# Vision tower layer on eight cores: one-column bias products, no fillers between the value tiles, norm vectors by products, eight expert loads without a wait

## The chip, the cores and the metric

One Trainium2 chip, eight cores, one launch. Every core runs the same program on its own two images of 49 tokens and reads its own copy of all weights. The metric is the device time of the slowest core in microseconds (us).

## The reference, cut to what matters

```python
x = patches @ W_patch + b_patch + pos_embed            # 98 tokens a core, 128 wide
coords = x @ W_coord + b_coord
spinor = x @ W_spinor + b_spinor                       # 4 wide
K0 = jnp.sum(spinor * spinor, axis=-1)
x_enh = (coords @ W_embed + b_embed) * K0[..., None] + x
h = (norm(x_enh) * ln_gamma + ln_beta) @ W_out + b_out
...
attn = einsum(Q, K) * decay                            # 8 heads of 16, no softmax
out = einsum(attn, V)
out = (out - mean) / sqrt(var + eps) * gn_w + gn_b     # mean and var per image and head
h = h + out
...
for e in range(64):                                    # and 2 shared experts
    routed = routed + silu(x @ Wg[e]) * (x @ Wu[e]) @ Wd[e] * gate[:, e:e+1]
h = h + shared + routed + layernorm(h)
```

## The kernel before, in words

The 98 tokens of a core lie along the free dimension and the 128 features on the partitions. All is float32; a product of TensorE takes two passes, and each pass is a record of its own. A short front comes first (patch embedding, the first norm, attention, the group norm, the router), then 66 experts (two shared, 64 routed), each with gate, up and down matrices of 128 x 128. Experts run in 15 units of mostly five (`SIZES`); the down products of a unit follow four units behind its gate and up (`LAG`). `product` splits a product into two halves of 64 output columns that the array runs side by side. The last two units are written by token, and VectorE copies the result to `out_sb`.

What sets the order:

- SP's queue carries the large loads: three parts of patches and patch weights (`in_embed`, L260), the second part of `mats` (L261: the attention matrices and the router, 226 KB), then 32 loads of experts (L267; the first has four experts, each other has two, 384 KB). Load 0 goes out once the second part of the patches has landed (L262). Loads 0 to 11 follow without a wait; from load 12 on (`PACED_FROM`) load i waits until load i - 4 (`AHEAD`) has landed. All weights have their own place in `raw_w`, so no load waits for a buffer.
- ScalarE's queue carries the first part of `mats`, `coord`, and, behind its copy `w_man`, the two vectors of the group norm (L345), each element to a partition of its own.
- TensorE's order is written out by hand. `keep_clock` (L610) puts in products of ones whose result nobody reads ("fillers", 128 columns in bf16, counts in `FILL`). L629 and L635 sum a constant column (`W_out` times `ln_beta`, plus `b_out`), repeated over 96 columns; only column 0 is read (L455). L637 adds the spinor's bias over all 98 tokens ahead of L645. Then the scores (L694), five fillers, four tiles of values (L707) with one filler between each two, sums for the group norm (L711, L716), and `h_gn` times the centring matrix (L719, L720), for which GpSimd makes `h_gn` (L314) once `gn_cols` has landed.
- ScalarE scales the values into `v_pairs` (L376) and then loads the table for logarithm and exponential (L379). VectorE makes `decay_all` (L503) and the four `attn` tiles (L508).
- After unit 2's third expert a product spreads the gates (L779) for VectorE's transposes (L586).

Of the kernel before, what the change touches and what calls it, by code (L numbers as in the profile page):

```python
# [49 lines left out]
PACED_FROM, AHEAD = 12, 4  # L50
# [10 lines left out]
FILL = dict(start=38, constants=2, v0=2, hsq=1, scores=5, av=1, stats=8, groups=18, att=5, norm=1)  # L61
# [21 lines left out]
def build(nc, embed_d, mats_d, gn_d, coord_d, spare_d, experts_d, out):  # L83
    with ExitStack() as ctx:
# [3 lines left out]
        def sem(name):  # L88
            return ctx.enter_context(nc.semaphore(name))
# [4 lines left out]
        coord = sb("coord", [DIM, W_ONES.stop])  # L94

# [23 lines left out]
        gn_cols = sb("gn_cols", [DIM, 2])  # L119
        key_sq = sb("key_sq", [DIM, 1])  # L120
# [78 lines left out]
        a_man_w, a_cog, a_spin, a_man, a_esq, a_sd0, a_hsq, a_sd1, a_own, a_k, a_key, a_v = (  # L199
            sem(f"a_{n}") for n in ("man_w", "cog", "spin", "man", "esq", "sd0", "hsq", "sd1", "own", "k", "key", "v"))  # L200
# [3 lines left out]
        v_mask, v_rows = sem("v_mask"), sem("v_rows")  # L204
# [8 lines left out]
        g_spin = sem("g_spin")  # L213
# [42 lines left out]
        def _(sp):  # L256
            for i, loaded in enumerate(in_embed):
                end = E_CHUNK[EMBED_START[i + 1] - 1] if i < len(EMBED_LOADS) - 1 else E_SPIN
                cols = slice(E_CHUNK[EMBED_START[i]].start, end.stop)
                sp.dma_start(embed_in[:, cols], embed_d[:, cols]).then_inc(loaded, 16)  # L260
            sp.dma_start(mats[:, SECOND], mats_d[:, SECOND]).then_inc(in_second, 16)  # L261
            sp.wait_ge(in_embed[1], 16)  # L262
            for i in range(len(LOADS)):
                if i >= PACED_FROM:
                    sp.wait_ge(in_experts[i - AHEAD], 16)
# [7 lines left out]
        def _(pool):  # L273
# [7 lines left out]

            nc.gpsimd.affine_select(out=ident[:], in_=ones.broadcast_to([DIM, DIM]), pattern=[[-1, DIM]],
# [30 lines left out]
            pool.wait_ge(in_gn, 16)  # L313
# [23 lines left out]
        def _(act):  # L337
            act.dma_start(mats[:, FIRST], mats_d[:, FIRST]).then_inc(in_first, 16)
            act.wait_ge(v_rows, 1)
            act.dma_start(coord[0:COORD + 1, :], coord_d).then_inc(in_coord, 16)  # L340
            nc.scalar.preload_act_table_set("sqrt_and_others")  # L341
# [3 lines left out]
            act.dma_start(gn_cols[:], gn_d.rearrange("o k d -> d (o k)"),  # L345
                          allow_slow_non_contiguous=True).then_inc(in_gn, 16)
# [5 lines left out]
            nc.scalar.activation(spin_sq[0:SPINOR, :], ps[0:SPINOR, 3, 0:TOK], ACT.Square).then_inc(a_spin, 1)  # L352
# [13 lines left out]
            for i in range(IMAGES):  # L366
# [7 lines left out]
            act.wait_ge(v_key, 1)  # L374
            act.wait_ge(p_v, 1)
            nc.scalar.activation(v_pairs[:, :, 0::2, :],  # L376
                                 ps[:, 3, 0:DIM].rearrange("p (t j d) -> p t j d", j=TILE_HEADS, d=HD), ACT.Copy,
# [224 lines left out]
        def _(pe):  # L602
# [98 lines left out]
            for t in range(TILES):  # L701
                if t > 0:
                    keep_clock("av", 7)
# [131 lines left out]
```

## Time and profile before

| | us |
|---|---|
| median of 3 runs (lowest to highest) | 64.39 (64.1 to 65.69) |
| the profiled execution | 64.41 |
| its span on the slowest core (6) | 62.2 |
| spans of the other cores | 59.2 to 61.9 |
| TensorE busy on core 6 | 57.3 |

The profile is of one execution, on its slowest core unless a row says otherwise. The span goes from the first to the last instruction; what lies around it belongs to the time as well. Matmuls are pipelined, so their durations overlap: what one costs is read from its start to the start of the next. PEld rows (weight loads) overlap the products. A DMA "lands" when its last part has arrived.

### The profile page before, as it was taken

What the parts mean: (1) busy time and instruction counts of PE and PEld (TensorE: products, weight loads), DVE (VectorE), ACT (ScalarE), POOL (GpSimd) and SP (SyncE); (2) the same over time, 40 slices, a digit from 0 to 9 for tenths busy, and PEclk for the clock granted to TensorE, in tenths of its full rate; (3) what the DMA queues carried; (4) which work ended last, traced back from release to release, by engine and by line L of the source; (5) the groups of instructions that cost most, each with busy time, mean ns of one, the idle gap of its engine ahead of it and who ended that gap; (6) DMA issues with size and microseconds to landing.
All of it is one profiled execution on the core that took longest, in us unless ns stands there. A gap on an engine that the chain in (4) does not pass through costs nothing.

```text
span 62.2 us, 2369 instructions; the slowest of 8 cores (59.2 to 62.2 us)
## 1 busy us (share of the span) xinstructions
PE 57.3 (92%) x1021; PEld 52.1 (84%) x1021; DVE 31.4 (51%) x93; ACT 18.0 (29%) x43; POOL 21.5 (35%) x37
## 2 busy tenths in 40 slices
PE   4999999999998999999998999999889869999950
PEld 4997857988687998979997999999789759999830
DVE  3915033278535245769999084482617531674110
ACT  0610015237944343933330303213030303222000
POOL 5870060000004002055897261733707060653300
PEclk9999999999999999999999999999999999999999
DMA  0696479988989999689999998999999999600001
GB/s 0 124 255 170 135 190 249 261 277 182 275 271 356 373 316 375 194 282 233 243 216 358 302 256 237 265 298 299 292 330 311 325 324 273 252 0 11 0 0 32
DMA packets 5740, 14.22 MB, mean 229 GB/s; under 512 B 887, under 2 KB 1625, under 8 KB 5730
## 3 DMA queue, kind: packets, MB, share of 16 engines
q1 hardware_dynamic: 5296, 13.98, 75.9%
q10 hardware_dynamic: 434, 0.09, 1.0%
q8 instruction: 8, 0.13, 0.8%
q14 instruction: 2, 0.02, 0.1%
HBM read 14.02 MB, written 0.05 MB: 226 GB/s over the span
## 4 chain that ended last, share of the span: by engine, by line
DMA 64%; PE 15%; SPq 15%; issue 1%; DVE 0%
DMA raw_w<-in_experts 56%; SPq L267 14%; PE ps L614 13%; DMA embed_in<-in_embed 7%; PE ps L615 2%; SPq L260 1%; DVE out_sb L599 0%
## 5 line engine op out<-in xcount | busy, mean ns | idle before, releaser
L614 PE MATMUL ps<-x2T,raw_w 128*64 128x98 f32 x248 | 28.8, 249 | 1.4 <-DMA raw_w<-in_experts 1.2
L615 PE MATMUL ps<-x2T,raw_w 128*64 128x98 f32 x248 | 28.9, 249 | 0.0
L614 PEld LDWEIGHTS ps<-x2T,raw_w 128*64 128x64 f32 x248 | 23.2, 136 | 2.6 <-DMA raw_w<-in_experts 1.7
L615 PEld LDWEIGHTS ps<-x2T,raw_w 128*64 128x64 f32 x248 | 23.1, 136 | 0.0
L334 POOL TENSOR_TENSOR gated<-hid,spread 128x490 f32<-128x490 f32 (+2 forms) x14 | 14.4, 1031 | 14.9 <-DVE hid L575 14.8
L615 PE MATMUL ps<-gated,raw_w 128*64 128x98 f32 x124 | 18.0, 247 | 0.0
L614 PE MATMUL ps<-gated,raw_w 128*64 128x98 f32 x124 | 18.0, 247 | 0.0
L575 DVE TENSOR_TENSOR hid<-silu,ps 128x490 f32<-128x490 f32 (+3 forms) x15 | 8.9, 596 | 12.0 <-ACT silu L416 12.0
L416 ACT ACTIVATE silu<-ps 128x490 f32<-128x490 f32 (+2 forms) x14 | 7.4, 531 | 23.2 <-PE ps L615 23.2
L615 PEld LDWEIGHTS ps<-gated,raw_w 128*64 128x64 f32 x124 | 12.9, 137 | 0.0
L614 PEld LDWEIGHTS ps<-gated,raw_w 128*64 128x64 f32 x124 | 12.9, 137 | 0.0
L586 DVE STREAM_TRANSPOSE spread<-ps 128x640 f32<-128x640 f32 (+2 forms) x15 | 11.0, 740 | 0.5 <-PE ps L779 0.5
L610 PE MATMUL ps<-const-bfloat16-1.0 128*128 128x128 bf16 x83 | 8.7, 262 | 0.8 <-PEq L828 0.8
L610 PEld LDWEIGHTS ps<-const-bfloat16-1.0 128*128 128x128 bf16 x83 | 7.1, 121 | 1.4 <-issue 1.0
L314 POOL TENSOR_SCALAR h_gn<-h_scaled,b_full,gn_cols 128x98 f32<-128x98 f32 x1 | 0.8, 777 | 9.4 <-DMA gn_cols<-in_gn 9.4
L329 POOL TENSOR_TENSOR gated<-hid,rstd 128x392 f32<-128x392 f32 x1 | 0.9, 948 | 3.4 <-DVE hid L575 3.4
L614 PE MATMUL ps<-embed_in 128*64 128x98 f32 x12 | 2.1, 306 | 0.0
L615 PE MATMUL ps<-embed_in 128*64 128x98 f32 x12 | 2.1, 305 | 0.0
L341 ACT ACT_TABLE_LOAD x1 | 1.3, 1283 | 2.1 <-DVE coord L428 2.1
L614 PEld LDWEIGHTS ps<-embed_in 128*64 128x64 f32 x12 | 1.4, 170 | 0.5 <-issue 0.4
L318 POOL TENSOR_TENSOR residual<-h2T,x2T 128x98 f32<-128x98 f32 x1 | 0.4, 393 | 4.0 <-DVE x2T L545 4.0
L307 POOL COPY wq_one<-mats 128x64 f32<-128x64 f32 x2 | 0.4, 236 | 3.7 <-DMA mats<-in_mats 3.7
(189 smaller groups left out, 70.2 us busy)
## 6 DMA issues: line engine op xcount, KB each, us to landing
raw_w<-in_experts SPq DMA_DIRECT2D x31, 384.0 KB, 5.7
raw_w<-in_experts SPq DMA_DIRECT2D x1, 768.0 KB, 6.7
embed_in<-in_embed SPq DMA_DIRECT2D x2, 226.0 KB, 4.1
embed_in<-in_embed SPq DMA_DIRECT2D x1, 253.5 KB, 5.7
mats<-in_mats SPq DMA_DIRECT2D x1, 226.0 KB, 5.9
mats<-in_mats ACTq DMA_DIRECT2D x1, 65.0 KB, 3.8
out_t<-out_sb SPq DMA_DIRECT2D x1, 49.0 KB
coord<-in_coord ACTq DMA_DIRECT2D x1, 18.2 KB
```

Source lines behind the costliest of these rows:

```text
L260: sp.dma_start(embed_in[:, cols], embed_d[:, cols]).then_inc(loaded, 16)
L267: sp.dma_start(raw_w[:, es, :], experts_d[:, es, :]).then_inc(in_experts[i], 16)
L314: nc.gpsimd.tensor_scalar(h_gn[:], h_scaled[:], b_full[:], gn_bias, ALU.add, ALU.add).then_inc(g_hgn, 1)
L329: link(nc.gpsimd.tensor_tensor(target, source, rstd2[:].unsqueeze(1).broadcast_to([128, size, TOK]), ALU.mult))
L334: nc.gpsimd.tensor_tensor(target, source, gates, ALU.mult).then_inc(g_gated, 1)
L341: nc.scalar.preload_act_table_set("sqrt_and_others")
L416: nc.scalar.activation(silu[:, n % RING, unit_cols(n)], source, ACT.Silu).then_inc(a_silu, 1)
L575: nc.vector.tensor_tensor(hid[:, n % HID_RING, unit_cols(n)], silu[:, n % RING, unit_cols(n)], ps[:, UP_BANKS[n % RING], unit_cols(n)], AL ...
L586: nc.vector.transpose(spread[:, n % SPREAD_RING, 0:size * DIM], by_token.rearrange("p b e -> p e b").unsqueeze(3) .broadcast_to([128, size ...
L610: mm(ps[:, bank, 384:512], filler, filler, start=True, stop=True)
L614: mm(out_ap[0:COLS], weights[:, 0:COLS], moving, start=start, stop=stop)
L615: return mm(out_ap[COLS:], weights[:, COLS:], moving, start=start, stop=stop)
```

## The change

- L629 and L635 write one column, with two fillers (`pair`) behind the first. L637 becomes a one-column product beside them (into column 1), VectorE copies it to `spin_bias`, and ScalarE adds it as the bias of its square (L352). Fillers: `start` 37 for 38, `constants` 3 for 2.
- SP waits for the second part of the patches before the second part of `mats`, not behind it.
- Only loads 12 to 23 wait; loads 24 to 31 are issued one behind the other.
- The group norm's vectors arrive as one row of `gn` (zeroed by GpSimd), issued early on ScalarE's queue; two products with ones turn them into columns, and VectorE copies those to `gn_cols`.
- Fillers behind the scores: 2 for 5. None between the tiles of values.
- VectorE scales the values into `v_pairs` in place of ScalarE, ahead of the `attn` tiles.
- The product that spreads the gates runs as two halves.

```diff
-PACED_FROM, AHEAD = 12, 4
+PACED, AHEAD = range(12, 24), 4
...
-FILL = dict(start=38, constants=2, v0=2, hsq=1, scores=5, av=1, stats=8, groups=18, att=5, norm=1)
+FILL = dict(start=37, pair=2, constants=3, v0=2, hsq=1, scores=2, stats=8, groups=18, att=5, norm=1)
...
+            sp.wait_ge(in_embed[1], 16)
             sp.dma_start(mats[:, SECOND], mats_d[:, SECOND]).then_inc(in_second, 16)
-            sp.wait_ge(in_embed[1], 16)
             for i in range(len(LOADS)):
-                if i >= PACED_FROM:
+                if i in PACED:
                     sp.wait_ge(in_experts[i - AHEAD], 16)
...
+            nc.gpsimd.memset(gn[:].rearrange("p k d -> p (k d)"), 0.0).then_inc(g_rows, 1)
...
-            pool.wait_ge(in_gn, 16)
+            pool.wait_ge(v_gn, 1)
             nc.gpsimd.tensor_scalar(h_gn[:], h_scaled[:], b_full[:], gn_bias, ALU.add, ALU.add).then_inc(g_hgn, 1)
...
+            act.wait_ge(g_rows, 1)
+            act.dma_start(gn[0:1, :, :], gn_d).then_inc(in_gn, 16)
...
-            act.dma_start(gn_cols[:], gn_d.rearrange("o k d -> d (o k)"),
-                          allow_slow_non_contiguous=True).then_inc(in_gn, 16)
...
-            nc.scalar.activation(spin_sq[0:SPINOR, :], ps[0:SPINOR, 3, 0:TOK], ACT.Square).then_inc(a_spin, 1)
+            act.wait_ge(v_bfull, 2)
+            nc.scalar.activation(spin_sq[0:SPINOR, :], ps[0:SPINOR, 3, 0:TOK], ACT.Square,
+                                 bias=spin_bias[0:SPINOR, :]).then_inc(a_spin, 1)
...
-            act.wait_ge(v_key, 1)
-            act.wait_ge(p_v, 1)
-            nc.scalar.activation(v_pairs[:, :, 0::2, :],
-                                 ps[:, 3, 0:DIM].rearrange("p (t j d) -> p t j d", j=TILE_HEADS, d=HD), ACT.Copy,
-                                 scale=r_key[:]).then_inc(a_v, 1)
...
+            nc.vector.tensor_copy(spin_bias[0:SPINOR, :], ps[0:SPINOR, 6, 1:2]).then_inc(v_bfull, 1)
...
+            dve.wait_ge(v_key, 1)
+            dve.wait_ge(v_pads, 4)
+            dve.wait_ge(p_v, 1)
+            nc.vector.tensor_scalar(v_pairs[:, :, 0::2, :],
+                                    ps[:, 3, 0:DIM].rearrange("p (t j d) -> p t j d", j=TILE_HEADS, d=HD), r_key[:], None,
+                                    ALU.mult).then_inc(v_values, 1)
...
+            dve.wait_ge(p_gn, 1)
+            nc.vector.tensor_copy(gn_cols[:], ps[:, 7, 0:192:96]).then_inc(v_gn, 1)
...
-            both = mats[:, A_LNB].broadcast_to([DIM, 96])
-            mm(ps[:, 6, 0:96], mats[:, A_WOUT], both, start=True, stop=False)
+            mm(ps[:, 6, 0:1], mats[:, A_WOUT], mats[:, A_LNB], start=True, stop=False)
+            keep_clock("pair")
...
-            mm(ps[:, 6, 0:96], coord[:, W_BOUT], coord[:, W_ONES].broadcast_to([DIM, 96]), start=False,
-               stop=True).then_inc(p_bias, 1)
-            mm(ps[0:SPINOR, 3, 0:TOK], coord[:, W_SPIN], coord[:, W_BC].broadcast_to([DIM, TOK]), start=True, stop=False)
+            mm(ps[:, 6, 0:1], coord[:, W_BOUT], coord[:, W_ONES], start=False, stop=True)
+            mm(ps[0:SPINOR, 6, 1:2], coord[:, W_SPIN], coord[:, W_BC], start=True, stop=True).then_inc(p_bias, 1)
...
+            pe.wait_ge(in_gn, 16)
+            for k in range(2):
+                last = mm(ps[:, 7, k * 96:(k + 1) * 96], gn[:, k, :], coord[:, W_ONES].broadcast_to([DIM, 96]), start=True,
+                          stop=True)
+            last.then_inc(p_gn, 1)
             pe.wait_ge(a_own, IMAGES)
-            pe.wait_ge(a_v, 1)
+            pe.wait_ge(v_values, 1)
             for t in range(TILES):
-                if t > 0:
-                    keep_clock("av", 7)
...
+            pe.wait_ge(v_gn, 1)
             keep_clock("stats", 1)
...
-                        mm(ps[:, 2, 256:512], replica[:].rearrange("p j r -> p (j r)"),
-                           gate[:].rearrange("p b e -> p (b e)"), start=True, stop=True).then_inc(p_spread, 1)
+                        product(ps[:, 2, 256:512], replica[:].rearrange("p j r -> p (j r)"),
+                                gate[:].rearrange("p b e -> p (b e)"), True, True).then_inc(p_spread, 1)
```

## Rows read from the trace of the kernel before

**Rows 1.** Spans and clocks of the cores: us, mean granted TensorE clock.

```profile
core 4: 59.2 us, clock 1.000
core 6: 62.2 us, clock 1.000
```

**Rows 2.** Section 4, shares of the chain: core 4 by engine, core 6 by line.

```profile
PE 93%; DVE 1%; ACT 1%; issue 1%; DVEq 0%
...
DMA raw_w<-in_experts 56%; SPq L267 14%; PE ps L614 13%; DMA embed_in<-in_embed 7%; PE ps L615 2%; SPq L260 1%; DVE out_sb L599 0%
```

**Rows 3.** Chain of waits in order of time, core 6: start, duration, what.

```profile
15.33 12.57 DMA raw_w<-in_experts
...
27.92 6.74 DMA raw_w<-in_experts
...
45.30 5.21 DMA raw_w<-in_experts
...
59.98 0.29 DVE out_sb L599
```

**Rows 4.** Busy time by stretch, core 6; last come clock, DMA share, GB/s.

```profile
4.50:8.00 3.50, 3.50 (x32) 2.65 (x29) 0.93 (x5) 0.28 (x1) 0.00 (x0) 1.00 0.59 146
8.00:16.00 8.00, 7.89 (x77) 6.26 (x76) 3.98 (x16) 3.37 (x13) 1.01 (x3) 1.00 0.89 237
16.00:24.00 8.00, 7.66 (x122) 6.65 (x119) 3.44 (x18) 3.57 (x12) 1.17 (x2) 1.00 0.96 328
...
40.00:48.00 8.00, 7.59 (x181) 7.39 (x179) 4.27 (x6) 1.74 (x3) 3.22 (x4) 1.00 0.99 306
```

**Rows 5.** DMA issues, core 6: size of one, us from issue to landing.

```profile
embed_in<-in_embed SPq DMA_DIRECT2D x2, 226.0 KB, 4.1
embed_in<-in_embed SPq DMA_DIRECT2D x1, 253.5 KB, 5.7
mats<-in_mats SPq DMA_DIRECT2D x1, 226.0 KB, 5.9
...
gn_cols<-in_gn ACTq DMA_DIRECT2D x1, 1.0 KB, 10.7
```

**Rows 6.** Timeline of SP's DMA issues, core 6: start, duration, what.

```profile
2.19 0.43 SPq L261 DMA_DIRECT2D mats<-in_mats  x1
...
25.10 1.22 SPq L267 DMA_DIRECT2D raw_w<-in_experts  x2
```

**Rows 7.** Timeline of TensorE, start to 8 us, core 6.

```profile
0.83 4.21 PE L610 MATMUL ps<-const-bfloat16-1.0 128*128 128x128 bf16 x38 [0.83 <-PEq L828]
...
5.83 0.74 PE L629 MATMUL ps<-mats 128*128 128x96 f32 x2
6.50 0.34 PE L614 MATMUL ps<-embed_in 128*64 128x98 f32 x1
...
7.36 0.28 PE L634 MATMUL ps<-coord 128*128 128x1 f32 x2
7.50 0.44 PE L635 MATMUL ps<-coord 128*128 128x96 f32 x2
7.87 0.34 PE L637 MATMUL ps<-coord 128*4 128x98 f32 x2
```

**Rows 8.** Timeline of VectorE and TensorE, 15.9 to 20 us, core 6.

```profile
15.95 0.76 DVE L508 TENSOR_TENSOR attn<-ps,decay_all 128x98 f32<-128x98 f32 x4 [0.32 <-PE ps L694]
...
16.35 0.37 PE L707 MATMUL ps<-attn,v_pairs 49*32 49x49 f32 x8
16.65 0.23 PE L610 MATMUL ps<-const-bfloat16-1.0 128*128 128x128 bf16 x1
16.81 0.37 PE L707 MATMUL ps<-attn,v_pairs 49*32 49x49 f32 x8
...
19.40 0.46 PE L719 MATMUL ps<-h_gn,center 128*128 128x98 f32 x2 [0.25 <-POOL h_gn L314]
```

**Rows 9.** Timeline of TensorE, gate spread, core 6.

```profile
26.81 0.70 PE L779 MATMUL ps<-gate,replica 98*128 98x256 f32 x2
```

More of the change, by code:

```diff
@@ L94, in build @@
         coord = sb("coord", [DIM, W_ONES.stop])
+        gn = sb("gn", [DIM, 2, DIM])
         ident = sb("ident", [DIM, DIM])
@@ L119, in build @@
         gn_cols = sb("gn_cols", [DIM, 2])
+        spin_bias = sb("spin_bias", [DIM, 1])
         key_sq = sb("key_sq", [DIM, 1])
@@ L197, in build @@
         p_gate, p_up, p_down = sem("p_gate"), sem("p_up"), sem("p_down")
-        a_man_w, a_cog, a_spin, a_man, a_esq, a_sd0, a_hsq, a_sd1, a_own, a_k, a_key, a_v = (
-            sem(f"a_{n}") for n in ("man_w", "cog", "spin", "man", "esq", "sd0", "hsq", "sd1", "own", "k", "key", "v"))
+        a_man_w, a_cog, a_spin, a_man, a_esq, a_sd0, a_hsq, a_sd1, a_own, a_k, a_key = (
+            sem(f"a_{n}") for n in ("man_w", "cog", "spin", "man", "esq", "sd0", "hsq", "sd1", "own", "k", "key"))
         a_stats, a_msq, a_lngn, a_rgn, a_norm, a_h2sq, a_ln, a_rstd2, a_exp, a_silu = (
             sem(f"a_{n}") for n in ("stats", "msq", "lngn", "rgn", "norm", "h2sq", "ln", "rstd2", "exp", "silu"))
-        v_mask, v_rows = sem("v_mask"), sem("v_rows")
+        v_values = sem("v_values")
+        v_mask, v_rows, v_gn, p_gn = sem("v_mask"), sem("v_rows"), sem("v_gn"), sem("p_gn")
         v_const, v_same, v_pads, v_center, v_og, v_cgn, v_decay, v_bfull, v_bcen, v_wfull, v_x, v_bent, v_h, v_inv, v_hscaled = (
@@ L212, in build @@
             sem(f"v_{n}") for n in ("first", "max", "gate", "spread", "hid", "summed", "out"))
-        g_spin = sem("g_spin")
+        g_spin, g_rows = sem("g_spin"), sem("g_rows")
         g_sent, g_ident, g_groups, g_replica, g_pads, g_wq, g_bk, g_hgn, g_res, g_gated = (
@@ L519, in _ @@
             dve.wait_ge(v_center, 1)
-            dve.wait_ge(in_gn, 16)
+            dve.wait_ge(v_gn, 1)
             nc.vector.tensor_scalar(center_gn[:], center[:], gn_gain, None, ALU.mult).then_inc(v_cgn, 1)
@@ L644, in _ @@
             pe.wait_ge(v_x, 1)
-            mm(ps[0:SPINOR, 3, 0:TOK], embed_in[:, E_SPIN], xT[:], start=False, stop=True).then_inc(p_spin, 1)
+            mm(ps[0:SPINOR, 3, 0:TOK], embed_in[:, E_SPIN], xT[:], start=True, stop=True).then_inc(p_spin, 1)
             pe.wait_ge(a_man_w, 1)
```

## Prediction

> **What bounds the kernel now.** Spans and clocks come first [rows 1]: eight cores run the same program on their own images, the clock is full on both, and core 6 takes 62.2 us where core 4 takes 59.2. The chain of waits says why [rows 2]: on core 4 it is TensorE for 93% of the span, with no load in it; on core 6 over half of it is `raw_w<-in_experts`, the expert weights. The metric is the slowest core, so the expert stream sets the time.
>
> The chain in order of time shows how [rows 3]. Load 11 is issued at 15.33 and lands at 27.90; its landing lets SP issue load 15, and so on in hops of four loads (`AHEAD`): load 15 at 34.66, load 23 at 45.28, load 27 (experts 56 and 57) at 50.51. From there TensorE runs without a gap until VectorE's copy of the output starts at 59.98, and the span ends at 62.2: 11.7 us lie behind that landing. The 9.5 us of TensorE in it are 10 experts of gate and up and 30 of down, 10 x 4 + 30 x 2 = 100 passes (halves side by side, two passes per float32 product), so two experts (12 passes) take at most 1.1 us, while a paced load arrives every (50.51 - 27.90) / 16 = 1.41 us. TensorE therefore catches up with the stream before load 27. Behind it the small last units carry more downs per expert, and it falls back.
>
> So for core 6: span = landing of load 27 + 11.7. What TensorE saves earlier than that only lengthens its waits for loads.
>
> **TensorE's parts (core 6).** Single columns: the 96-column product L629 starts at 5.83 and the next work at 6.50, so 0.67 us [rows 7]. One column costs 0.14 where the clock is high (L634, 7.36 to 7.50); at the slower pace of this stretch I double it, 0.28, and the two new fillers cost 0.11 each (the start row has 38 in 4.21 us, of which one goes, -0.11). 0.67 becomes 0.50; with the filler gone, -0.28, of which I keep 0.2, since the clock rises about here (the passes get shorter) and earlier passes run slow. L635 goes from 0.37 to 0.14 (-0.23); L637 shrinks likewise: its own 0.34 is near the 0.28 of L634, its start-to-start gap must be near 0.14 then (-0.1); one more filler costs 0.05, half of 0.11 at twice the clock. Front: -0.5. The third part of the patches took 5.7 us to land [rows 5] and was issued one issue of 0.43 before `mats` at 2.19 [rows 6], so it lands at about 7.5. TensorE reaches it behind L637 (7.87), its own work and two fillers, at about 8.3, and now at about 7.8: still behind the landing on core 6. The bias copy `spin_bias` lies on VectorE beside the products of that part.
>
> Scores: three fillers fewer (-0.16), two products with 96 columns more, each at most the 0.46 of L719 [rows 8], so between nothing, where they lie under the wait for the first `attn` tile, and +0.76: I take +0.15, as that wait is there before (VectorE starts its tiles at 15.95, TensorE the values at 16.35). VectorE's copy of the values (ScalarE did the same work) stands ahead of the `attn` tiles; between nothing and one VectorE pass of some 0.3, inside that term. Values: tile to filler is 0.30, filler to tile 0.16 (16.35, 16.65, 16.81), so three fillers give back 0.48; `attn` tiles come every 0.76 / 4 = 0.19 us and keep up. Below, nothing, if the switch from tile to tile costs as much by itself. `h_gn`: TensorE sat 0.25 us idle for it at 19.40; the contiguous row lands early and the wait goes: -0.25. The gate spread as two halves: between 0 and half of its 0.70 [rows 9]; I take 0.15. Sum: -0.5 + 0.15 - 0.48 - 0.25 - 0.15 = about -1.2 on core 6. On core 4, whose end TensorE sets, it is without the 0.25: 59.2 becomes some 58.2. On core 6 this lies beside the stream and is worth nothing.
>
> **The stream's parts.** (1) SP now waits for the second part of the patches before it issues the 226 KB of `mats`. Queued behind that wait are `mats` and all 32 loads. The wait itself was there ahead of load 0, so load 0 moves by at least the 0.43 of an issue [rows 6]. At most the bytes count in full: in 4.5 to 8.0 us the DMA engines were only 59% busy [rows 4], so `mats` then travelled in room that nothing else used, and now it travels ahead of the experts: 231 KB at the 237 GB/s of 8 to 16 us is 0.98. I take +0.5, near the lower end, as the patches ahead of it no longer share the engines with it. GpSimd's `wq_one` and `bk_diag` and through them TensorE's L674 wait for `mats`. The second patches, issued at about 2.19 - 0.86 = 1.3 and on their way for some 4 us [rows 5], land at about 5.5; with the old 5.9 us on top `mats` lands at 11.4 and not at 8.1. If TensorE waits there, its front loses what it gained, which on core 6 costs nothing, as the stream ends last.
>
> (2) The element-wise `gn` transfer goes: 1 KB that took 10.7 us to land, in the midst of the stream [rows 5]. Below, nothing. Above, all that 8 to 16 us (237 GB/s) lacks against 16 to 24 us (328 GB/s): 91 x 8 = 0.73 MB, 2.2 us. I take -0.3: the transfer is tiny, and most of that stretch is the stream's own start. By the Trainium skill (DMA: Bandwidth & Descriptors, Specifications) pieces under 512 B make the DMA engine read, modify and write, which agrees with its slow landing; what it costs its neighbours no row shows.
>
> (3) Loads 24 to 31 without a wait. Load 24 follows load 23 instead of the landing of load 20. What it can give is in the four loads from 45.30 to 50.51, 1.30 us each. Against a gain: the engines were already 99% busy in 40 to 48 us [rows 4]. For one: the rate there was 306 GB/s, and with a deep queue and no issue going on (16 to 24 us) 328. Four loads are 1.57 MB: 4.8 instead of 5.2 us, -0.4. At the best pace in the trace (load 12 is issued, so load 8 has landed, at 25.10 [rows 6]; load 11 lands at 27.90: three loads at 0.93) it would be -1.5. At 8 to 16 us' 237 GB/s, the other deep-queue stretch, 6.6 us: +1.4. I take -0.6.
>
> The Trainium skill (HBM Reference, Bandwidth) puts the share of a core at about 358 GB/s when both cores of a pair stream. The 328 of 16 to 24 us agrees; at 358 the four loads would take 4.4 us, -0.8, and the sum below would be 63.8.
>
> Sum for core 6: +0.5 - 0.3 - 0.6 = -0.4, so load 27 lands at 50.1, the span is 61.8. The profiled run took 64.41 for a span of 62.2, 2.2 around it, and the median of the runs is 64.39, the same. Forecast: 64.0.
>
> **Rivals.**
> B, the tail pays in full (chance 0.2): the eight loads come at 0.93 us. Load 27 gains 1.5, less 0.2 from (1) and (2). Then load 23 decides: 45.28 + 0.2 + 4 x 1.1 + 11.7 = 61.6 at most, about 61.1 if two experts take 1.0: time 63.3. For it: loads land bunched in hops, the sign of a queue that is refilled late. Against: 99% busy engines.
>
> C, the tiny `gn` pieces were what held the stream down (0.13): of the 2.2 us half comes back (-1.1; with +0.5 and -0.6 as above 63.2) or all (62.1); its middle is 62.7. For it: 237 against 328 GB/s just while it was in flight. Against: the engines were not idle then but 89% busy, and the whole of the stream's start lies there too.
>
> D, slower (0.17): a deep queue lets the quick DMA engines run ahead and a load completes only with its slowest part. In the first, unpaced phase a load took 12.57 us to land, where paced ones take 5 to 7 [rows 3]. If loads 24 to 31 go at 237 GB/s (+1.4) and `mats` costs its 0.98 with nothing back from `gn`, the span is 64.6 and the time 66.8; with half of that, 65.6. It decides the sign once load 27 lands later than 50.5, and exceeds 2% from 51.8.
>
> A, the forecast (0.5): the small terms nearly cancel, TensorE's 1.2 us vanish in waits for loads: 63.4 to 64.8.
>
> **Range and chances.** A measurement of this kernel tells about 2% from no change: 63.1 to 65.7. B lies just inside, C mostly below, most of D above. Faster: C and a part of B and of A, 0.24; slower: the greater part of D, 0.13; same 0.63. For 8 in 10 the range goes from just above C's middle, 62.9, to a mild D, 65.3.
>
> **What would show it.** Right: on the slowest cores the chain of waits still goes through `raw_w<-in_experts`, TensorE's waits for loads grow by about 1 us, its expert work starts some 1.2 us sooner, single columns follow in 0.14 us, the values' tiles at 0.30, `h_gn` ends well ahead of its product, the stretch 40 to 48 us stays within 300 to 330 GB/s. Wrong: a chain that is TensorE throughout on the slowest core (then its saving counts in full, towards 62), 8 to 16 us at over 280 GB/s (C), loads 24 to 27 under 1.1 us apart (B) or over 1.5 (D), or `mats` landing so late that TensorE waits at L674 by more than a microsecond.

## The result and the profile after

| | before | after |
|---|---|---|
| median of the runs, us | 64.78 (64.1 to 65.69, 4 runs) | 65.81 (65.23 to 66.69, 4 runs) |
| ratio, 95% interval | | 1.023 (1.016 to 1.031) |
| profiled execution, us | 64.41 | 65.87 |
| span of its slowest core, us | 62.2 (core 6) | 64.1 (core 3) |
| first expert product on the eight cores, us | 20.6 to 22.1 | 20.0 to 21.2 |

The change makes the kernel 2.3% slower. The forecast was 64.0 us, no change, with 62.9 to 65.3 for eight cases in ten; 65.81 lies above it. Here and below a ratio compares the quick executions of each kernel (within 1.5% of its quickest), and a median takes in all of them, those too in which a core's clock fell. Spans and clocks of the changed kernel (answering to [rows 1]):

```profile
core 1: 60.9 us, clock 1.000
...
core 3: 64.1 us, clock 0.973
...
core 5: 64.0 us, clock 0.973
core 6: 64.0 us, clock 1.000
core 7: 61.2 us, clock 1.000
```

Three cores at 64 us set the time, and two of them have lost some clock. The page's shares of the chain that ended last, core 3 (answering to [rows 2]):

```profile
PE 86%; issue 6%; DVE 2%; ACT 1%; DVEq 0%
```

`raw_w<-in_experts`, 56% of that chain before, is gone from it. TensorE is the chain, with 6% "issue": it stood still while the profile shows nothing that it waited for. Where that is, the stretches of core 3 tell (busy columns of PE, PEld, DVE, ACT, POOL, then granted clock, DMA share, GB/s; answering to [rows 4]):

```profile
8.00:16.00 8.00, 7.86 (x77) 6.36 (x75) 4.45 (x19) 3.99 (x12) 1.01 (x3) 1.00 0.96 251
16.00:24.00 8.00, 7.68 (x141) 7.04 (x141) 3.87 (x21) 3.48 (x14) 1.13 (x2) 1.00 1.02 330
...
40.00:48.00 8.00, 5.78 (x130) 5.65 (x127) 3.36 (x5) 1.16 (x2) 2.29 (x2) 0.95 0.98 284
46.00:48.00 2.00, 1.57 (x29) 1.57 (x30) 0.53 (x1) 0.58 (x1) 0.00 (x0) 0.81 1.02 295
48.00:50.00 2.00, 2.00 (x28) 2.00 (x27) 0.89 (x2) 0.00 (x0) 1.11 (x1) 0.50 0.99 336
50.00:52.00 2.00, 2.00 (x44) 2.00 (x42) 0.35 (x1) 0.58 (x1) 0.00 (x0) 0.84 0.83 322
```

In 40 to 48 us TensorE is busy for 5.8 us of 8; then its clock is at 0.50, the lower of its two levels, for two microseconds and more, at 28 matmul records in 2 us instead of some 45. Core 3's TensorE there (start, duration; in brackets the idle time before):

```profile
43.94 0.25 PE L625 MATMUL ps<-x2T,raw_w 128*64 128x98 f32 x1
43.97 0.25 PE L626 MATMUL ps<-gated,raw_w 128*64 128x98 f32 x1
46.43 0.24 PE L625 MATMUL ps<-x2T,raw_w 128*64 128x98 f32 x1 [2.22 <-issue]
```

A hole of 2.4 us, with no load as its releaser. (Holes are given here from the start of one pass to the start of the next, less the usual 0.084 us; the number in a row's brackets is up to 0.3 us less, as it starts at the modelled end of the matmul.) The DMA queues of core 3 from 43 to 45 us show what else was going on:

```profile
q1 hardware_dynamic: 220, 0.59, 101.3%
q8 instruction: 1, 0.02, 3.1%
```

One packet of the queue "instruction", counted on the same 16 DMA engines as the expert loads of q1; it runs from 43.95 to 44.93 us, and TensorE goes on 1.5 us behind its end. The whole span has eight of them:

```profile
q8 instruction: 8, 0.13, 0.8%
```

0.13 MB in 8 packets is 16 KB each. Counting the passes of expert products (rows of L625 on `raw_w`; a pass is one such row and the row of L626 beside it) up to each hole gives the pattern. It is the same to one or two, as single records are missing, on every core that has a hole there:

```
before   122, 186, 250, 314   (up to 0.5 us each)
after    58, 121, 185, 248, 312   (0.3 to 2.9 us)
```

A distance of 64, to one, each time. From one such row to the next there are two weight loads and two matmuls, so 64 of them are 256 instructions; 16 KB are then 64 bytes for each. TensorE is waiting for its own next instructions. In the changed kernel the hole behind 248 is 0.7 to 2.9 us on six cores (core 1's 0.75 us there ended with a load, and core 7 has none), the one behind 312 is 0.7 to 1.7 us on four. The Trainium skill (Runtime: NRT & Kernel Launch, Instruction fetch mechanics) has instruction memory refilled in 16 KiB blocks of 256 instructions, by the sequencer's own DMA, "mostly hidden". The trace agrees with the block and its size (16 KB, 256 instructions); in this kernel's tail the refill is not hidden.

What the tail's deep queue does to it: expert loads (issues of core 3: KB each, median us from issue to landing; answering to [rows 5])

```profile
raw_w<-in_experts SPq DMA_DIRECT2D x31, 384.0 KB, 9.0
...
embed_in<-in_embed SPq DMA_DIRECT2D x1, 253.5 KB, 5.0
mats<-in_mats SPq DMA_DIRECT2D x1, 226.0 KB, 3.6
```

take 9.0 us to land in the median, 5.7 before. All are issued by 42.5 us:

```profile
37.14 5.35 SPq L270 DMA_DIRECT2D raw_w<-in_experts  x9
```

The instruction packet gets late too. Take the block that starts behind pass 186: by the count, the packet for the block after it comes while this one runs. From the block's start to that packet it took 1.9 to 3.3 us on the eight cores of the kernel before, and here 5.2 us on core 3 (38.7 to 43.95) and 5.1 to 5.8 us on cores 4 to 6. A block lasts 64 x 0.084 = 5.4 us, the packet 1.0 us, and TensorE goes on some 1.5 us behind its end, so what comes more than about 3 us after the block's start stops TensorE. That fits every core: delays of 3.7, 3.9, 5.2, 5.1, 5.8 and 5.1 us (cores 0, 2 to 6) went with holes of 0.7, 1.1, 2.4, 2.0, 2.9 and 2.1 us, and 2.8 and 2.1 us (cores 1 and 7) with none.

### The profile page after: what moved, and what is told of

It is laid out like the page before. It is cut to its first block, busy times and chain, and to the rows that moved or that the text cites. A ratio compares the mean times of both kernels' runs of the same rounds, so it can differ in the third digit from the quotient of the medians.

```text
span 64.0 us, 2376 instructions; the slowest of 8 cores (59.8 to 64.1 us)
## 1 busy us (share of the span) xinstructions
PE 57.4 (90%) x1023; PEld 53.3 (83%) x1023; DVE 32.1 (50%) x96; ACT 17.8 (28%) x42; POOL 21.8 (34%) x38
## 4 chain that ended last, share of the span: by engine, by line
PE 86%; issue 6%; DVE 2%; ACT 1%; DVEq 0%
PE ps L626 35%; PE ps L625 26%; PE ps L621 9%; PE ps L720 1%; PE ps L639 1%; PE ps L711 1%; PE ps L684 1%; PE ps L660 1%; DVE att_cen L540 1%; PE ps L673 1%; PE ps L666 1%; PE ps L741 1%; PE ps L696 1%; PE ps L653 1%; PE ps L644 1%
## 5 line engine op out<-in xcount | busy, mean ns | idle before, releaser
L625 PE MATMUL ps<-x2T,raw_w 128*64 128x98 f32 x248 | 30.2, 255 | 2.6 <-issue 2.6
L626 PE MATMUL ps<-x2T,raw_w 128*64 128x98 f32 x248 | 30.2, 255 | 0.0
L626 PEld LDWEIGHTS ps<-x2T,raw_w 128*64 128x64 f32 x248 | 24.6, 142 | 3.0 <-issue 2.8
L625 PEld LDWEIGHTS ps<-x2T,raw_w 128*64 128x64 f32 x248 | 24.6, 142 | 0.2
L626 PE MATMUL ps<-gated,raw_w 128*64 128x98 f32 x124 | 18.7, 254 | 0.1
L625 PE MATMUL ps<-gated,raw_w 128*64 128x98 f32 x124 | 18.6, 253 | 0.0
L626 PEld LDWEIGHTS ps<-gated,raw_w 128*64 128x64 f32 x124 | 13.5, 141 | 0.3 <-issue 0.3
L625 PEld LDWEIGHTS ps<-gated,raw_w 128*64 128x64 f32 x124 | 13.4, 141 | 0.0
L621 PE MATMUL ps<-const-bfloat16-1.0 128*128 128x128 bf16 x79 | 8.2, 265 | 0.8 <-PEq L842 0.8
L626 PE MATMUL ps<-embed_in 128*64 128x98 f32 x12 | 2.0, 301 | 0.0
L625 PE MATMUL ps<-embed_in 128*64 128x98 f32 x12 | 2.0, 301 | 0.0
L625 PEld LDWEIGHTS ps<-embed_in 128*64 128x64 f32 x12 | 1.3, 163 | 0.5 <-issue 0.4
```

Source lines behind the costliest of these rows:

```text
L621: mm(ps[:, bank, 384:512], filler, filler, start=True, stop=True)
L625: mm(out_ap[0:COLS], weights[:, 0:COLS], moving, start=start, stop=stop)
L626: return mm(out_ap[COLS:], weights[:, COLS:], moving, start=start, stop=stop)
```

## The experiments

Time is the median of all executions, "before" that of the kernel before on the same chip in the same session (its median lies between 64.8 and 66.7 over the sessions). A ratio is given with its interval where there were enough rounds. The chip of e1 to e4 granted 0.93 to 0.99 on nearly every core, before's too, so those are read by their traces more than by their times.

| kernel | us | before | ratio |
|---|---|---|---|
| e1 changed, tail paced | 64.71 | 66.48 | |
| e2 before, tail unpaced | 65.83 | 66.48 | |
| e3 changed, nothing paced | 67.6 | 66.48 | |
| e4 changed, paced by 3 | 68.91 | 66.48 | |
| a0 changed, unaltered | 68.11 | 66.11 | |
| e5 = e1 again | 65.8 | 66.11 | 1.000 (0.991 to 1.008) |
| e6 changed, paced by 5 | 66.29 | 66.11 | 1.001 (0.995 to 1.007) |
| e7 = e3, 16 fillers fewer | 69.06 | 66.11 | |
| e8 changed, wide columns | 66.53 | 66.65 | 1.010 (0.998 to 1.023) |
| e9 = e8, tail paced | 65.61 | 66.65 | 0.997 (0.992 to 1.002) |
| e10 before, `mats` moved | 66.84 | 66.65 | 1.013 (0.999 to 1.027) |
| f1 before, single columns | 65.33 | 64.96 | 1.022 (1.002 to 1.043) |
| f2 before, norm vectors by products | 63.94 | 64.96 | 0.991 (0.978 to 1.005) |
| f3 = e9, `mats` early | 66.39 | 64.96 | |
| g1 = e5, no fillers by the columns | 65.7 | 66.37 | 0.987 (0.981 to 0.992) |

### The tail: pacing put back, taken out, deepened

```diff
-    PACED, AHEAD = range(12, 24), 4
+    PACED, AHEAD = range(12, 32), 4      # e1, e5
+    PACED, AHEAD = range(12, 12), 4      # e3
+    PACED, AHEAD = range(12, 32), 3      # e4
+    PACED, AHEAD = range(12, 32), 5      # e6
```

and in the kernel before (e2):

```diff
-                if i >= PACED_FROM:
+                if PACED_FROM <= i < 24:
```

e1: 

> The changed kernel with one part undone: loads 24 to 31 wait again for the load four back. Theory T (the deep queue of the last eight loads delays the 16 KB instruction transfers that TensorE lives on, so it stands still without an instruction, and on two cores its clock falls): the stalls called issue of 1 to 2.9 us at 43 to 46 us and of 1.2 to 1.8 us at 48 to 52 us shrink to the 0 to 0.4 us they have in the kernel before, no core shows a clock under 0.99, and the front's gain of about 1 us shows as far as the stream allows: 63.3 to 64.2 us, ratio 0.98 to 0.995. Theory R (the move of mats behind the wait, and TensorE's earlier start, cost the time): the tail is not to blame and the time stays at 65.3 to 66.

e2: 

> The kernel before with only the unpaced tail (loads 24 to 31 one behind the other). Theory T: it gets the stalls at the same places of TensorE's program (after about 250 and 314 passes of expert products, one block of instructions each) and becomes slower, 65.5 to 66.8 us, ratio 1.01 to 1.035. Theory R: no stall over 0.5 us of this kind and a time within 1% of the kernel before, or a gain of up to 1 us as the last loads land sooner.

e3: 

> The changed kernel with no load waiting at all, 32 loads one behind the other. Theory T: the queue is deep during the whole stream, so the stalls appear at each block of instructions that TensorE reaches before the stream ends (after about 58, 121, 184, 248 passes), each 1 to 3 us; 66.5 to 70 us. Theory R: about the 65.8 us of the changed kernel, or faster, since no load is issued late.

e4: 

> The changed kernel with loads 12 to 31 all waiting, for the load three back in place of four. Theory T: the instruction transfers find a shorter queue, stalls of that kind are nearly gone (under 0.2 us), but the stream loses: three loads per 4 to 4.5 us instead of four per 5.4, so load 27 lands about 1 to 2 us later and the time is 64 to 66 us. Theory R: no difference in the stalls against four back.

With the pacing back (e1) the hole behind 248 is at most 0.66 us and there is none behind 312 (earlier ones, behind 58 and 122, are up to 1.15 us); the page's chain runs through the loads again:

```profile
DMA raw_w<-in_experts 65%; PE ps L625 10%; SPq L270 9%; DMA embed_in<-in_embed 7%; PE ps L626 2%; SPq L263 1%; SPq L265 1%; DVE out_sb L610 0%
```

The unpaced tail alone, on the old front (e2), makes the holes without any help: 2.8 us behind 250 on core 2, and on core 3, behind 314,

```profile
53.40 0.33 PE L615 MATMUL ps<-gated,raw_w 128*64 128x98 f32 x1 [2.89 <-issue]
```

Nothing paced (e3) moves the fault forward with the deep queue. Core 2's waits of TensorE, behind 58, 121, 185 and 248:

```profile
27.79 0.30 PE L626 MATMUL ps<-x2T,raw_w 128*64 128x98 f32 x1 [0.71 <-issue]
...
34.33 0.26 PE L626 MATMUL ps<-gated,raw_w 128*64 128x98 f32 x1 [0.66 <-issue]
...
41.17 0.30 PE L626 MATMUL ps<-x2T,raw_w 128*64 128x98 f32 x1 [0.88 <-issue]
...
49.12 0.24 PE L625 MATMUL ps<-x2T,raw_w 128*64 128x98 f32 x1 [2.35 <-issue]
```

The stream is then the quickest of all runs (337 and 333 GB/s in 24 to 32 and 32 to 40 us on core 0); its last load is issued by 36 us at the latest and has landed by 50.0 to 51.6, against 51.6 to 54.7 in the kernel before. The kernel is slower for it all the same. The last hole of core 2 ends at 49; behind 312, the queue empty by then, no core has one. A queue of three loads (e4) errs the other way: 241 and 236 GB/s on core 0 in 32 to 40 and 40 to 48 us, no block hole behind 186 or later, and waits for loads instead, such as core 3's

```profile
43.61 0.30 PE L625 MATMUL ps<-x2T,raw_w 128*64 128x98 f32 x1 [1.17 <-DMA raw_w<-in_experts]
```

So there are two faults on either side of a depth of four.

### Whether the holes belong to the program's bytes

a0 is the changed kernel again, for this chip. e7 is e3 with 16 fillers fewer ahead of the experts. A filler is a weight load and a matmul, so 32 instructions go, as many as eight passes have.

```diff
-FILL = dict(start=37, pair=2, constants=3, v0=2, hsq=1, scores=2, stats=8, groups=18, att=5, norm=1)
+FILL = dict(start=37, pair=2, constants=3, v0=2, hsq=1, scores=2, stats=8, groups=2, att=5, norm=1)
```

a0: 

> The changed kernel once more, unaltered, beside the next three. Theory T and the first result: 1 to 3% above the kernel before, stalls called issue of 1 to 3 us on most cores at the block boundaries after 248 and 312 passes of expert products.

e5: 

> The changed kernel with all loads from 12 on waiting for the load four back, now beside the changed kernel itself. Theory T: 1.0 to 2.5 us under the changed kernel and 0.5 to 1.5% under the kernel before. If instead the tail were harmless and the rest of the change the cost, it would equal the changed kernel within 0.5%.

e6: 

> The changed kernel, loads 12 to 31 waiting for the load five back. Theory T, with the instruction transfers at about 3 us behind four loads and 6 to 7 us behind an unlimited queue: about 4 us, so the blocks of 5.4 us still hold with stalls under 0.8 us, while the stream gets its missing bytes (over 300 GB/s at 32 to 48 us): 0.3 to 1 us under the version with four, 63.2 to 64.2 on a chip where the kernel before takes 64.6. If the stalls grow as fast as the stream gains, equal to four.

e7: 

> No load waits (as in the third run) and 16 fillers ahead of the norm (groups) are left out, so that TensorE's program is 32 instructions shorter in front of the experts. Theory T: the stalls belong to blocks of TensorE's instructions, so each comes 8 passes of expert products later (a pass is four instructions): after about 66, 129, 193 and 256 in place of 58, 121, 185 and 248. If they were waits for a certain load or buffer, they stay after 58, 121, 185 and 248. The time is that of the third run, 66 to 69 us, within a microsecond; the clock may fall in the gap that the fillers filled.

The holes of e7 stand behind 66, 129, 193, 256 and 320, eight later than in e3 and the change, on every core that has them. They belong to the place in the instruction stream, and not to a load, an expert or a moment. That settles the first cause. Core 4 behind 256:

```profile
51.72 0.24 PE L625 MATMUL ps<-x2T,raw_w 128*64 128x98 f32 x1 [2.89 <-issue]
```

On cores 3 to 5 of e7 the clock also fell at 19 to 20 us, ahead of the experts or at their start, where the fillers had stood, so its time is not to be compared.

Paced again, the changed kernel equals the one before (e5, 1.000), so within that interval the whole 2.3% came from the eight waits taken out; a0, unpaced in the same session, has a median 2.3 us above e5's. The expectation had e5 0.5 to 1.5% under before as well: the gain of the front was to show, and it did not. With five loads ahead (e6) it is level too, with holes of up to 1.96 us behind 185 and up to 2.0 behind 312.

### A second loss: cores that run the front at half speed

a0's times spread from 65.66 to 69.43, and the slowest core of its profiled execution, core 1 at 67.1 us, has its first expert product at 24.8 us. Its front (start, duration):

```profile
12.29 0.64 PE L662 MATMUL ps<-xT,center 128*128 128x98 f32 x2
12.72 0.63 PE L664 MATMUL ps<-b_full,center 128*128 128x98 f32 x2
```

and core 0's, the same two products:

```profile
9.76 0.39 PE L662 MATMUL ps<-xT,center 128*128 128x98 f32 x2
9.98 0.39 PE L664 MATMUL ps<-b_full,center 128*128 128x98 f32 x2
```

0.43 us from start to start against 0.22, up to 16 us, no wait in between: TensorE at the lower level. On four such cores the products are spaced like this from the first one at 4.9 us on, so the clock had not risen, where on the others it has by 4.7 to 6.5 us; the page writes 1.00 for it all the same. On the other three the clock fell between 8 and 10.5 us. This is seen on 7 of 80 cores in ten profiles of kernels with the single columns, and on none of 56 in the seven profiles with wide ones. Theory N: the single-column products leave TensorE too little to do just where its clock rises. e8 and e9 widen them again and set the fillers around them back to what before has (38 at the start, none behind the first product, 2):

```diff
-    mm(ps[:, 6, 0:1], mats[:, A_WOUT], mats[:, A_LNB], start=True, stop=False)
-    keep_clock("pair")
+    mm(ps[:, 6, 0:96], mats[:, A_WOUT], mats[:, A_LNB].broadcast_to([DIM, 96]), start=True, stop=False)
...
-    mm(ps[:, 6, 0:1], coord[:, W_BOUT], coord[:, W_ONES], start=False, stop=True)
-    mm(ps[0:SPINOR, 6, 1:2], coord[:, W_SPIN], coord[:, W_BC], start=True, stop=True).then_inc(p_bias, 1)
+    mm(ps[:, 6, 0:96], coord[:, W_BOUT], coord[:, W_ONES].broadcast_to([DIM, 96]), start=False, stop=True)
+    mm(ps[0:SPINOR, 6, 96:192], coord[:, W_SPIN], coord[:, W_BC].broadcast_to([DIM, 96]), start=True, ...
```

e8: 

> The changed kernel with the three products of the constants back at 96 columns and its fillers as before the change (38, none after the first product, 2); the loads of the tail stay unpaced. In five of the nine profiles taken so far with the narrow products, one or two cores run the chain from 8 to 16 us at 0.43 us a product instead of 0.22 to 0.30 and start the experts at 23 to 24.8 us instead of 20.0 to 21.2; none of the sixteen cores in two profiles of the front of before does. Theory N (the single columns give TensorE too little to do between 5 and 9 us, so its clock does not rise in some executions, or falls): here no core starts its experts after 21.8 us, no core runs 0.43 us a product after 9 us, the spans of undisturbed cores end below 65, and the time is 0.8 to 1.5 us under that of the change (68.1 on this kind of chip, 65.8 in the first measurement), ratio to before 1.00 to 1.015, what is left being the stalls on instruction blocks of the tail. Rival G (the waits for the embedding's parts, or the fillers taken out between the value tiles, do it): late starts on one core in about one execution of two again, ratio 1.02 to 1.04.

e9: 

> The candidate: the same front with wide products, and every load from 12 on paced by the one four before it. Theory N with the theory of the instruction blocks: neither late starts nor stalls over 1.2 us; the slowest core is bound by its loads as before; experts start 0.5 us later than with the narrow products, which the stream hides. Ratio to before 0.985 to 0.998, the spread of its times under that of the paced kernel with narrow products (64.75 to 67.51). If the stream alone sets the time in before and the front is worth nothing at all: ratio 1.00. If late starts come from something else in the change: ratio 1.00 to 1.01 with single cores over 65 us at full clock.

(The five profiles with late cores were among eight, not nine as the text of e8 says.) No core is late in either; e8's experts start at 20.6 to 21.4 us, its four executions end at 66.16 to 67.17 where a0's six reached 69.43, and its block holes are still there (2.1 us behind 250 on core 4). f1 has the single columns alone, on the front of before (their edit as in the change); g1 is e5 without the five fillers around them, to make theory N's cause stronger.

f1: 

> The kernel before with one part of the change: the products of the constants one column wide, with their fillers (37, 2, 3) and the bias of the square. Theory N (narrow products keep TensorE's clock low, in some executions, up to 16 us): in one profile in two a core runs products at 0.43 us from 8 to 16 us; among the timed executions some have a core over 65 us at a granted clock of 0.99 or more, which before shows in none of its 47; median 0.3 to 1 us over before's. Rival: the late starts need the value tiles without fillers or the vectors' products as well (the rest of the front): no such core, ratio 0.995 to 1.003.

g1: 

> The changed kernel, all loads from 12 on paced, with the narrow products and without the two and three fillers that stand around them. Theory N (the narrow products leave TensorE too little to do while its clock is to rise): with less work still, late starts come on more cores than with the fillers (6 of 72 core executions in nine profiles with narrow products, none of 56 in seven with wide ones): at least two of the eight cores run products at 0.43 us from 8 to 16 us or lose the clock there, and start the experts after 23 us; ratio to before 1.01 to 1.05. Rival (the six were something else, since the narrow products alone in the kernel before showed none): no core late, or one; the experts start 0.25 us sooner for the five fillers taken out, ratio 0.995 to 1.005.

Neither bears N out. f1 has no such core, in its profile or, by spans, in six executions; its three late cores (first product at 23.4 to 24.7 us) waited for `h_gn`, the fault of before that comes next. Its ratio of 1.022, with an interval from 1.002, is left without a cause shown. g1 has one late core of eight (24.3 us), no more than with the fillers, and is the quickest against before of all (0.987). Ten profiles with and seven without make the columns likely, and no more; the granted clocks point the same way (below 0.98 on 13 of 176 cores in the executions of e5 and g1, on 2 of 192 in those of e9 and f2, which are paced and have the norm products too, with wide columns). What lets the clock's rise slip away stays open. What a late core costs is plainer: it needs its experts' 35.5 us whole. In g1 (paced) it started at 24.3 and began its last product at 59.8, no later than cores that had waited for loads; in a0 it started at 24.8 and had block holes of 0.9, 2.0 and 1.5 us on top.

### What the kernel before loses: h_gn

e10 moves only the load of `mats` behind the wait; f3 is e9 with it back ahead of the wait.

```diff
-            sp.dma_start(mats[:, SECOND], mats_d[:, SECOND]).then_inc(in_second, 16)
             sp.wait_ge(in_embed[1], 16)
+            sp.dma_start(mats[:, SECOND], mats_d[:, SECOND]).then_inc(in_second, 16)
```

e10: 

> The kernel before with one edit: the load of the second part of the matrices behind the wait for the second part of the embedding. The prediction's step: the matrices land at 11.4 us instead of 8 or so, TensorE's query product and all behind it are 0.5 us later, ratio 1.00 to 1.008. What the trace of the changed kernel showed instead (matrices issued at 3.2 to 4 us, the copies of the queries 0.7 us later than before, no wait of TensorE for them): ratio 0.995 to 1.003, embedding's third part landing 0.7 us sooner, no idle time of TensorE ahead of the query product.

f3: 

> The changed kernel with wide products, all loads from 12 on paced, and the load of the second part of the matrices back ahead of the wait for the embedding: a candidate, and the price of that move. If the move is worth nothing (the matrices landed unwaited for either way): as the same kernel without it, ratio of the undisturbed executions 0.992 to 1.002 (0.997 there), median about 1 us under before's. If the load is better early (the kernel before with the move alone was 1.3% slower, interval -0.1 to 2.7%): ratio 0.985 to 0.99. No late starts, no low clocks beyond 3% of the cores.

In e10 `mats` lands in 4.0 us instead of 5.9 and TensorE does not wait for it; but the page's slowest core, 5, has this chain:

```profile
PE 74%; DMA 18%; issue 2%; POOL 1%; DVE 0%; POOLq 0%; ACT 0%
PE ps L614 46%; DMA gn_cols<-in_gn 18%; PE ps L615 11%; PE ps L610 11%; POOL h_gn L314 1%; PE ps L719 1%; PE ps L779 1%; PE ps L731 1%; PE ps L727 1%; PE ps L728 1%; PE ps L720 1%; PE ps L633 1%; PE ps L629 1%; DVE out_sb L599 0%; PE ps L768 0%
```

The element-wise load of the norm vectors, 11.7 us on its way, makes `h_gn` late, TensorE stands still for it, and the clock falls. TensorE's timeline:

```profile
20.08 0.75 PE L719 MATMUL ps<-h_gn,center 128*128 128x98 f32 x2 [1.25 <-POOL h_gn L314]
```

Its stretches (TensorE's busy time, granted clock, DMA share, GB/s):

```profile
18.00:20.00 2.00, 0.83 (x11) 0.88 0.96 291
20.00:22.00 2.00, 1.92 (x13) 0.50 1.02 352
```

That core starts its experts at 25.04 us. The profiles of e10 and f1 hold five cores with a low clock, and TensorE had waited for `h_gn` on all five. It is a weakness that the kernel before has by itself: in the 70 executions of it beside the runs on chips at full clock, 101 of 560 cores had a mean clock below 0.98, and in 40 of the 70 the slowest core was one of them. (Those executions have no trace; that `h_gn` is behind their low clocks as well is what f2 puts to the test.) f3 says nothing on the load's place: in each of its seven executions two to six cores had a mean clock of 0.90, in the profiled one from 30 us or so to the end at 0.81, on core 4 with TensorE busy throughout the 4 us before. It also has the norm products and lost the clock nevertheless, so these do not keep every core at full clock; the cause is not shown. Whether the move of `mats` makes these falls more frequent (12 of 32 cores in e10) stays open, and so does its price: 1.013, with 1 just inside the interval.

f2 puts the norm vectors' products into the kernel before, takes three fillers fewer behind the scores (2 for 5), and drops the fillers between the value tiles, whose bank the new copy reads:

```diff
+            act.wait_ge(g_rows, 1)
+            act.dma_start(gn[0:1, :, :], gn_d).then_inc(in_gn, 16)
-            act.dma_start(gn_cols[:], gn_d.rearrange("o k d -> d (o k)"), ...
...
+            pe.wait_ge(in_gn, 16)
+            for k in range(2):
+                last = mm(ps[:, 7, k * 96:(k + 1) * 96], gn[:, k, :], coord[:, W_ONES].broadcast_to([DIM, 96]), ...
+            last.then_inc(p_gn, 1)
...
-                if t > 0:
-                    keep_clock("av", 7)
```

f2: 

> The kernel before with another part alone: the norm vectors by two products and a copy of VectorE, and no fillers between the value tiles (the copy reads the bank that they write). Theory H (the late element-wise load of the vectors makes h_gn late, TensorE stands still before its product, 0.2 to 1.25 us, and above 1 us its clock falls, so that experts start at 24.5 to 25 us; before has a core with a low clock in 56 of 320 core executions and it is the slowest core in 19 of 40 executions): no idle time ahead of the product on h_gn, low clocks in under 3% of the cores, median of all executions 0.6 to 1.2 us under before's, ratio of the undisturbed executions 0.99 to 1.00. Rival (the falls come from the expert loads' waits): low clocks as often as before, ratio and medians equal within 0.3%.

`h_gn` on core 7 is made by 17.4 us, and its product follows with no idle time:

```profile
16.70 0.74 POOL L316 TENSOR_SCALAR h_gn<-h_scaled,b_full,gn_cols 128x98 f32<-128x98 f32 x1 [7.61 <-DVE gn_cols L515]
```

TensorE, the same core:

```profile
17.83 0.44 PE L728 MATMUL ps<-h_gn,center 128*128 128x98 f32 x2
```

One of 96 cores has a low clock (e9, with the same route: one of 96). The median falls from 64.96 to 63.94, 1.6%, and the highest of its 12 executions is 65.23 where before reached 68.71. Most of that is falls that no longer happen: the five executions of before without a core below 0.98 have a median of 64.13, and f2's eleven such have 63.94. The ratio is 0.991 with 1 in its interval, so f2 is not shown to be faster where no clock falls, and which of its three edits keeps the clock was not run apart. f2 has the lowest time of all kernels; e9, the change with pacing and wide columns, gains the same 1.6% in the median (65.61 against 66.65). g1 has the better ratio (0.987, clear of 1) and gains 1.0% in the median (65.7 against 66.37); the three were not run side by side.

## Why the prediction was wrong

**The front** came out near what was worked out on the mean, by other terms in part. Core 3 of the changed kernel:

```profile
7.22 0.28 PE L645 MATMUL ps<-coord 128*128 128x1 f32 x2
7.36 0.36 PE L646 MATMUL ps<-coord 128*128 128x1 f32 x2
...
15.59 0.29 PE L621 MATMUL ps<-const-bfloat16-1.0 128*128 128x128 bf16 x2
15.72 0.64 PE L711 MATMUL ps<-coord,gn 128*128 128x96 f32 x4
16.28 0.63 PE L720 MATMUL ps<-attn,v_pairs 49*32 49x49 f32 x32
16.84 0.38 PE L724 MATMUL ps<-second_moments,eps_col 1*128 1x4 f32 x2
...
17.89 0.44 PE L733 MATMUL ps<-h_gn,center 128*128 128x98 f32 x2
```

Single columns follow in 0.14 us, as said. The +0.15 for fewer fillers and the norm products held: from the first filler behind the scores to the values it is 0.69 us here (15.59 to 16.28, of which the norm products are 0.56), and it was 0.55 on core 6 before, from the row

```profile
15.80 0.46 PE L610 MATMUL ps<-const-bfloat16-1.0 128*128 128x128 bf16 x5
```

to the values at 16.35. The value tiles take 0.56 for all four (16.28 to 16.84), 0.14 a tile and not the 0.30 that I had as the mark: besides the fillers their switching went too. `h_gn` is no longer waited for. The first expert product comes at 20.6 us on the mean of the eight cores, not 21.5, so 0.9 sooner, and on core 6 at 20.03, not 22.13, 2.1 sooner for a forecast of 1.2 there; what lies around the span went from 2.2 to 1.8 us besides, which no row explains. That it is worth nothing beside the stream is what e5 shows, within its interval.

**`mats`, step (1), +0.5.** Mis-sized: no cost is seen. On the mean of the eight cores load 0 is issued at 5.2 us (5.3 before) and lands at 11.7 (11.8 before). I had `mats` land at 11.4 us with its old 5.9 us of flight; on core 3 it is issued at 5.1 and takes 3.6 (5.5 before on that core), and the third part of the patches takes 5.0 instead of 5.4. GpSimd's copies begin at 8.83 there, and TensorE did not wait.

**The norm vectors, step (2), -0.3, and rival C.** 8 to 16 us went from 237 to 267 GB/s on core 6,

```profile
8.00:16.00 8.00, 7.87 (x99) 6.57 (x99) 4.76 (x20) 4.49 (x13) 1.13 (x4) 1.00 0.93 267
```

and from 258 to 272 on the mean of the eight cores, not to the 280 that I had named for C (three cores pass it, as two did before). Load 11 lands 0.4 us sooner on the mean, where C had 1.1 and all terms together +0.2. So C falls. But the term looked at the smaller matter: what f2 gains goes with the transfer's lateness rather than its bytes, and I had priced that at 0.25 us on core 6 and called it hidden. I read one core; core 0 of that same profile idled 0.88 us for `h_gn`, and in e10 and f1 such a wait came ahead of a lower clock. In over half of the 70 a fallen clock sits on the slowest core. The prediction had no term for it; f2, which has that part, gains 1.6% in the median.

**The unpaced tail, step (3), -0.6, is the step that failed.** Its working looked at one consumer of the DMA engines, the loads, and even they hardly gained by it. Load 27 lands at 48.8 us on core 6 (50.5 before), but load 23, the last paced one, lands at 43.5 (45.3 before), so the gain was there ahead of the unpaced loads: the four from 23 to 27 took 5.4 us there (5.2 before), and 5.5 on the mean of the eight cores (5.6 before), for a forecast of -0.6. At 1.3 us a load B's mark, under 1.1, did not come, and that core 6's load 27 is near B's 49.2 is chance. And the sentence "span = landing of load 27 + 11.7" no longer held, as TensorE's own instructions come by DMA too and come later behind the deeper queue: on core 6 TensorE stood still for 2.1 and 1.7 us behind 248 and 312, and its span is 64.0 with load 27 at 48.8, 15.2 and not 11.7 behind it. Core 3's own sum: holes of 0.3, 0.6 and 2.4 us, and behind the last some 20 passes at 0.164 instead of 0.084, 1.6 us: about 5 us, more than the 0.6 of its front and the 1.2 of its wait for a load that were saved.

**Rival D** had the sign and a piece of the mechanism (a deep queue makes what is in it later), and its range, 65.6 to 66.8, held the time; but it put the time down to late loads and the test to load 27, which came sooner (48.1 on the mean of the eight cores, 48.7 before), so that its range held the time is chance. The mark "a chain that is TensorE throughout" did come, with the opposite of what I wrote for it: I read it as TensorE's saving counting in full, towards 62. The holes, up to 0.4 us at 122 and 0.5 at 314, were in the trace of before, as was its queue "instruction", and I passed over both.

## What to carry to other kernels

Waits that pace a stream of loads also keep the queue short for everything else that uses it, the engine's own instructions among it: before they go, look for short idle times with the releaser "issue", count the instructions between them, and ask what the refill stands behind. Read idle times on all cores, not on the slowest of one execution, and ask of each how near it is to costing the clock: the version without a wait that was priced at 0.25 us has a median lower by 1.6%, most of it from executions in which the clock fell. And when a change of several parts comes out slower, its parts may have opposite signs: here one, put into the kernel before, lowers the median by 1.6%, and another made the whole 2.3% slower.

## What the hardware showed that was not expected

- TensorE's instructions came in packets of 16 KB, one in 256 instructions. The one for the block that starts behind pass 250 came 1.9 to 3.3 us after the start of the block before it behind four queued loads of 384 KB (before), and up to 5.8 us after it behind more (the change); TensorE resumed some 1.5 us after a packet's end. The Trainium skill (DMA: Bandwidth & Descriptors, Queues, rings and completion order) has each DMA engine take its queues in turn. Whether that accounts for a refill that is later behind the deeper queue of loads, and which part of the way is slow, no run separated.
- Of eleven standstills of 2.2 us or more among the experts, six were followed by the lower level for about 3 us (1.6 us more on core 3 of the change), and five were not: 2.8 us on core 2 of e2, 2.6 on core 2 of e3, 2.3 on core 5 of a0, and 3.1 on cores 3 and 4 of e7. Idle times of 0.48, 0.57, 1.07, 1.25 and 1.37 us ahead of the `h_gn` product were followed by the lower level too (f1, e10), 0.88 (before) and 0.84 (e2) were not: the length alone does not tell.
- Four cores whose products were spaced as at the lower level at 6.5 us kept that spacing until about 16 us, and the profile's clock column showed 1.00 for them. The distance between equal products (0.43 or 0.22 us) is the surer sign.
